# A two-layer graph and expert kernel: zeros in larger pieces, weights and small products later, results of the second experts one step sooner

## The chip, the cores and the metric

The kernel runs on one core of a Trainium2 chip. The metric is the device time of one execution in microseconds. An execution of the kernel before takes 702.63 us as the median of three runs (702.08 to 703.57).

## What is computed

Input are 2,048 rows of 256 numbers and a 2,048 x 2,048 adjacency matrix with few entries. Two layers follow, each a graph step and a step with experts, each added to its input. Cut to what matters:

```python
x = x + L0_gnn(layernorm(x), adj)      # inc = adj + mask / sqrt(count); inc @ x / rowsum(inc)
x = x + L0_ffn(layernorm(x))           # 64 experts, top 2 of sigmoid scores, hidden 128, plus a shared expert
x = x + L1_gnn(layernorm(x), adj, adj) # attention over adj, and adj @ (x @ W), with gates
x = x + L1_ffn(layernorm(x))           # 8 experts, top 2, hidden 256

# L1_ffn, for each token and chosen expert e:
h = relu(x @ W1[e] + b1[e])
y = h @ W2[e] + b2[e]
y = (y - mean(y)) / sqrt(var(y) + 1e-5) * gamma[e] + beta[e]
out = sum(softmax(top2_logits) * y)    # over the two
```

## The kernel before

The program is written engine by engine. Each engine has its own list of steps in hand-made order, and semaphores join them. SyncE (SP) issues nearly all plain DMAs, POOL the row scatters.

**Adjacency stage.** The 16 row tiles of the adjacency matrix (128 x 2048, 1,024 KB each) come in through four buffers (`adj4`). For each, ScalarE makes a mask (`mask_adj`, L619 and L621), VectorE forms the incidence tile (L891, L896) and TensorE multiplies it with the rows (L1434). VectorE then normalises the finished rows (L922, which waits for ScalarE's root of L626, and L925), TensorE transposes them (L1454), forms the expert logits (L1464) and counts ranks (L1477, L1487). POOL picks (L482, L483), and scatters each row into the table `x0_dram`, where every one of the 64 experts of the first layer has its slots (L497). The first 96 rows (`M0`) of each expert's slots must hold zeros where no row is put; `zero_rows` (L315) writes them in eight DMAs of eight experts each, from a zeroed tile of 128 partitions. POOL's first scatter waits for all of them. `zero_piece` (L319) does the same for the table of the second layer, `x1_dram`, in pieces of 8,224 bytes of each of the 128 partitions, sixteen times. Adjacency loads and zeros share SyncE's queue: `next_adj` (L324) waits until VectorE has freed a buffer, issues the load of tile t + 4, then in its steps 0, 1 and 2 three, three and two `zero_rows`, and later one `zero_piece` each. In step 3 it issues three weights (`sw13`, `sw2`, `wgnn`: 512, 256 and 512 KB), needed by the shared expert at the end of the stage.

**First experts.** The shared expert, then 64 experts in steps: TensorE transposes an expert's 96 rows (L1570), forms hidden values (L1576) and the result (L1595); ScalarE gives tanh, VectorE the gate (`gate_h`, L1073) and a copy of the result (`copy_y`, L1081). On VectorE `small_weights` (L996) stands in the adjacency stage: it cuts `b2` into three bf16 parts (L963 to L967) and makes two small operands (L1000, L1001). SyncE stores the cut `b2` behind the adjacency loads, after a wait for `b2_cut_ready`.

**Graph attention**, in steps of TensorE's products (L1676, L1681).

**Second experts.** The 4,096 pairs of token and expert are sorted into 39 tiles of 128 rows (`T1`). For tile t TensorE does `hidden1` (L1739), `rows_in` (L1570) and `down1` (L1750, L1751) into one of four banks; ScalarE copies and applies relu (L802, L810, L817); VectorE takes statistics of the result (L1369, L1377), ScalarE its root (`sd_y`, L821), VectorE the reciprocal (L1360) and the two passes with mean, gamma, deviation and beta (L1364, L1372), and POOL scatters the rows (L579). `down1(t)` waits until tile t - 4 has left its bank (`y_ready`). In the first steps routing for the last row tile is still under way, woven in by hand: VectorE's `choose(last)` (L934, L936), POOL's counts (L486), TensorE's `rank` (L1477, L1487) and `carry` (L1477), and VectorE's `other_tiles` (L1240), a chain of small operations that say which expert each further tile has; TensorE's `spread_tiles` (L1694) needs it. At the end VectorE forms the weights (`weigh1`) and adds the pairs to the rows in 32 operations (L1401).

## Time and profile before

| what | value |
|---|---|
| median of three runs | 702.63 us (702.08 to 703.57) |
| the profiled execution's own time | 703.41 us |
| its span | 701.6 us |
| TensorE busy | 647.4 us, 92% |
| VectorE busy | 488.2 us, 70% |
| ScalarE busy | 333.2 us, 47% |
| POOL busy | 331.7 us, 47% |
| mean granted TensorE clock | 0.979 |
| DMA queue of SyncE | 48,694 packets, 107.88 MB, 47.2% of 16 engines |

The span is the stretch from the first to the last recorded instruction of one execution; the time of an execution holds some 1.8 us more around it. A busy share is an average over stages with different limits, so that what a change in one stage is worth is read from that stage: from what the engine that carries the chain waits for there.

### The profile page before, as it was taken

How to read it: one execution, taken by the hardware profiler on the slowest of the kernel's cores; microseconds unless marked ns; L12 is line 12 of the kernel's file. 1: busy time of each engine (PE TensorE's matmuls, PEld its weight loads, DVE VectorE, ACT ScalarE, POOL GpSimd, SP SyncE). 2: the span in 40 equal slices, each digit the busy share in tenths (PEclk: the TensorE clock that was granted, in tenths of full speed). 3: DMA queues.
4: the chain of work that ended last, by engine and by line, in shares of the span. 5: the costliest groups of instructions: out<-in, count | busy, mean ns of one | idle time of the engine just before them, and what ended most of it. 6: DMA issues, size and time to landing. Idle time of an engine off the chain costs nothing.

```text
span 701.6 us, 15247 instructions
## 1 busy us (share of the span) xinstructions
PE 647.4 (92%) x3993; PEld 567.5 (81%) x3994; DVE 488.2 (70%) x1334; ACT 333.2 (47%) x698; POOL 331.7 (47%) x514
## 2 busy tenths in 40 slices
PE   3998999999999999979999999999999998899970
PEld 3877888888899999868888888888888887688860
DVE  5777888876554545567488778767787654666678
ACT  5945655512333333237634443444344437487860
POOL 2005688885465566600000355554475525655551
PEclk9999999999999999989999999999999999999995
DMA  9999988992699999482083122322223016443357
GB/s 338 239 306 344 320 260 274 395 383 73 185 329 311 289 303 309 140 287 74 2 300 119 61 77 83 128 83 83 76 83 127 23 38 202 123 124 113 89 172 244
DMA packets 61021, 131.66 MB, mean 188 GB/s; under 512 B 9283, under 2 KB 39255, under 8 KB 54566
## 3 DMA queue, kind: packets, MB, share of 16 engines
q1 hardware_dynamic: 48694, 107.88, 47.2%
q0 software_dynamic: 8016, 16.83, 6.7%
q10 hardware_dynamic: 4256, 6.29, 2.6%
q8 instruction: 24, 0.39, 0.2%
q14 instruction: 31, 0.25, 0.1%
HBM read 88.76 MB, written 45.22 MB: 191 GB/s over the span
## 4 chain that ended last, share of the span: by engine, by line
PE 69%; DVE 13%; issue 5%; POOL 4%; DMA 4%; SPq 3%; ACT 2%; ACTq 1%; DVEq 0%; POOLq 0%
PE bank L1681 14%; PE bank L1676 13%; PE bank L1576 8%; PE bank L1434 6%; PE bank L1595 4%; PE bank L1739 4%; PE bank L1750 3%; PE bank L1570 2%; DMA w_sb<-in_adjb 2%; PE banks L1511 2%; PE bank L1647 2%; PE bank L1649 2%; SPq L316 2%; DVE xs L1401 2%; POOL pick_k L483 2%
## 5 line engine op out<-in xcount | busy, mean ns | idle before, releaser
L472 POOL COPY mx<-mxr 128x2 f32 (+1 forms) x29 | 27.7, 955 | 221.5 <-DVE ixr L936 221.4
L1681 PE MATMUL bank<-rowsP,inc_buf 128*128 128x257 f32 x512 | 116.5, 380 | 0.0
L1676 PE MATMUL bank<-rowsQ,adj_buf 128*128 128x258 f32 x512 | 115.0, 382 | 0.0
L1434 PE MATMUL bank<-rowsP,inc_buf 128*128 128x257 f32 x480 | 110.6, 382 | 0.0
L1676 PEld LDWEIGHTS bank<-rowsQ,adj_buf 128*128 128x128 f32 x512 | 95.6, 189 | 13.8
L1681 PEld LDWEIGHTS bank<-rowsP,inc_buf 128*128 128x128 f32 x512 | 95.7, 190 | 13.5 <-issue 0.2
L1434 PEld LDWEIGHTS bank<-rowsP,inc_buf 128*128 128x128 f32 x480 | 88.8, 190 | 11.5
L497 POOL DMA_INDIRECT x_dram<-xio,slot x64 | 65.3, 1020 | 30.8 <-issue 22.2
L525 POOL DMA_INDIRECT pairs_dram<-slbc,idx_t x64 | 60.1, 940 | 41.0 <-DVE slbc L1084 26.7
L579 POOL DMA_INDIRECT pairs_dram<-slbc,idx_t x39 | 39.7, 1017 | 30.7 <-POOL idx_t L572 12.0
L762 ACT ACTIVATE negs<-negs 128x2048 f32<-128x2048 f32 x16 | 30.6, 1911 | 39.9 <-DVE negs L1281 39.9
L1075 DVE SCALAR_TENSOR_TENSOR av<-th,bank 128x96 f32<-128x96 f32 x64 | 16.2, 253 | 39.7 <-ACT th L698 39.7
L1739 PE MATMUL bank<-xT_t,wm 128*128 128x128 f32 x312 | 42.3, 279 | 0.9 <-ACT xT_t L817 0.7
L1739 PEld LDWEIGHTS bank<-xT_t,wm 128*128 128x128 f32 x312 | 38.1, 193 | 6.1 <-issue 1.8
L1288 DVE SCALAR_TENSOR_TENSOR inc_buf<-adj_buf,negs 128x2048 f32<-128x2048 f32 x16 | 36.6, 2288 | 3.4 <-ACT negs L762 3.0
L1281 DVE SCALAR_TENSOR_TENSOR negs<-negs 128x2048 f32<-128x2048 f32 x16 | 36.7, 2292 | 0.6
L633 ACT ACTIVATE xT_t<-bank 128x256 f32<-128x256 f32 x46 | 17.4, 379 | 41.2 <-PE bank L1454 41.2
L1279 DVE TENSOR_TENSOR negs<-slbc,rowsQ 128x2048 f32<-128x2048 f32 x16 | 36.5, 2282 | 0.1
L626 ACT ACTIVATE rsl<-mvl,eps_sb 128x1 f32<-128x1 f32 x32 | 9.4, 294 | 55.5 <-DVE mvl L907 55.5
L1750 PE MATMUL bank<-w_sb,g_t 128*128 x120 | 32.5, 395 | 3.3 <-DVE slbc L1372 3.2
L692 ACT ACTIVATE xT_t<-bank 128x192 f32<-128x192 f32 x64 | 21.0, 330 | 29.2 <-PE bank L1570 21.0
L1576 PE MATMUL bank<-xT_t,wm 128*128 128x96 f32 x256 | 33.9, 275 | 0.3 <-ACT xT_t L692 0.3
(256 smaller groups left out, 1393.5 us busy)
## 6 DMA issues: line engine op xcount, KB each, us to landing
adj_buf<-in_adjb SPq DMA_DIRECT2D x24, 1024.0 KB, 4.8
x_dram<-rowsQ SPq DMA_DIRECT2D x16, 1028.0 KB, 16.0
wm<-in_moe SPq DMA_DIRECT2D x32, 384.0 KB, 3.9
w_sb<-in_moe SPq DMA_DIRECT2D x32, 384.0 KB, 5.1
w_sb<-in_adjb SPq DMA_DIRECT2D x8, 1024.0 KB, 9.7
x_dram<-rowsQ SPq DMA_DIRECT2D x8, 771.0 KB, 15.3
xio<-x_dram SPq DMA_DIRECT2D x64, 96.4 KB, 4.6
adj_buf<-x_dram SPq DMA_DIRECT2D x39, 128.5 KB, 2.4
```

What stands on the lines that cost most here:

```text
L497: pool.indirect_dma_start(out=(x0_dram, x1_dram)[layer], out_offset=bass.IndirectOffsetOnAxis(ap=slot4[:, r, k:k + 1], axis=0), in_=xio[:, ...
L525: pool.indirect_dma_start(out=pairs[0], out_offset=bass.IndirectOffsetOnAxis(ap=idx_t[0:M0, v, 0:1], axis=0), in_=y8[0:M0, v, :], in_offse ...
L579: pool.indirect_dma_start(out=pairs[1], out_offset=bass.IndirectOffsetOnAxis(ap=idx_t[:, v, 0:1], axis=0), in_=y8[:, v, :], in_offset=None ...
L1279: link(dve.tensor_tensor(v(negs[:, :]), slbc[:, bass.ds(t * P, P)].unsqueeze(1).to_broadcast([P, NT, P]), rowsQ[:, :, DA + 3:DA + 4].to_br ...
L1281: dve.scalar_tensor_tensor(out=negs[:, :], in0=negs[:, :], scalar=0.01, in1=negs[:, :], op0=ALU.mult, op1=ALU.min).then_inc(s["exponents_r ...
L1288: dve.scalar_tensor_tensor(out=inc_buf[:, half, :], in0=adj_buf[:, half, :], scalar=0.0, in1=negs[:, :], op0=ALU.not_equal, op1=ALU.mult). ...
L1434: last = pe.matmul(bank[2 + half][:, 0:D + 1], inc_buf[:, half, j * P:(j + 1) * P], rowsP[:, j, 0:D + 1], start=(j == 0), stop=(j == NT - 1))
L1576: last = pe.matmul(bank[2 + half][:, v * P:v * P + n], w[:, v * D + k * P:v * D + (k + 1) * P], xT_t[:, half, k, 0:n], start=(k == 0), sto ...
L1676: last = pe.matmul(bank[2 + half][:, 0:DA], adj_buf[:, half, j * P:(j + 1) * P], rowsQ[:, j, 0:DA], start=(j == 0), stop=(j == NT - 1))
L1681: last = pe.matmul(bank[half][:, 0:D + 1], inc_buf[:, half, j * P:(j + 1) * P], rowsP[:, j, 0:D + 1], start=(j == 0), stop=(j == NT - 1))
L1739: last = pe.matmul(bank[2 + half][:, c * P:(c + 1) * P], w1_t[:, half, k * H1 + c * P:k * H1 + (c + 1) * P], xT_t[:, half, k, :], start=(k ...
L1750: pe.matmul(y_banks[u][:, 0:D], g_t[:, half, k, :], w2_sb[:, bass.ds(e, 1), k * D:(k + 1) * D].rearrange("p a d -> p (a d)"), start=(k == ...
```

## The change

It has five parts. The line numbers of the kernel after are larger by one from L292 on, and by some more where the diff adds lines.

1. `zero_rows` writes the same zeros in the same eight DMAs, but reads them from 12 partitions in place of 96, 2,056 numbers (8,224 bytes) of each, and the same ones for each of the eight experts.
2. The three weights go out behind the last adjacency load and its zeros, in place of in step 3.
3. `small_weights` moves on VectorE from step 5 of the adjacency stage to step 2 of the first experts, and the store of `b2`, with the wait for it, moves on SyncE behind the eight first `load_x`.
4. In the second experts VectorE finishes tile t - 1 in step t where it finished tile t - 2, with a new order inside the step; ScalarE's root of tile t - 2 stands where that of t - 3 stood; the wait for gamma and beta stands one step sooner.
5. On TensorE `rank(last)` moves behind `hidden1(4)` and `rows_in(5)`, and `carry(last)` behind `hidden1(5)` and `rows_in(6)`.

```diff
--- before.py
+++ after.py
@@ -289,6 +289,7 @@
         x1_tiled = x1_dram.rearrange("(t p) d -> t p d", p=P)
         x1_pieces = x1_dram[0:E1 * N, :].rearrange("(b p r) d -> b p (r d)", p=P, r=8)
         FULL = 16 * TOPK * (NT // U)
+        x0_blocks = x0_dram.rearrange("(e q r) d -> e q (r d)", e=E0, r=8)
         x0_tiled = x0_dram.rearrange("(e s) d -> e s d", e=E0)
         CONSTS = 8
 
@@ -313,8 +314,8 @@
                 sp.dma_start(wm8[w], moe0[bass.ds(t, 1), :, :].rearrange("a p n -> (a p) n")).then_inc(wm_in[w], 16)
 
             def zero_rows(b):
-                sp.dma_start(x0_tiled[8 * b:8 * b + 8, 0:M0, :].rearrange("e r d -> r e d"),
-                             zeros[0:M0, 0:8 * DX].rearrange("p (e d) -> p e d", e=8)).then_inc(s["x0_zeroed"], 16)
+                sp.dma_start(x0_blocks[8 * b:8 * b + 8, 0:M0 // 8, :].rearrange("e q n -> q e n"),
+                             zeros[0:M0 // 8, 0:8 * DX].unsqueeze(1).to_broadcast([M0 // 8, 8, 8 * DX])).then_inc(s["x0_zeroed"], 16)
 
             def zero_piece(b):
                 sp.dma_start(x1_pieces[bass.ds(b, 1), :, :].rearrange("a p n -> (a p) n"), zeros[:, 0:8 * DX]).then_inc(s["x1_zeroed"], 16)
@@ -327,15 +328,12 @@
                 if c < 4:
                     for b in range(3 * c, min(3 * c + 3, E0 // 8)):
                         zero_rows(b)
-                    if c == 3:
-                        for dst, src in ((sw13_sb[:, :, :], sw13), (sw2_sb[:, :, :], sw2), (wc_sb[:, :, 0:2 * D], wgnn)):
-                            sp.dma_start(dst, src).then_inc(s["late_in"], 16)
                 else:
                     zero_piece(t - 4)
 
             sweep(sp, next_adj, 0, 4, NT - 4, NT - 4, 4)
-            sp.wait_ge(s["b2_cut_ready"], 1)
-            sp.dma_start(b2_dram.rearrange("k (p c) -> p k c", p=P), b2_cut[:, :, :]).then_inc(s["b2_stored"], 16)
+            for dst, src in ((sw13_sb[:, :, :], sw13), (sw2_sb[:, :, :], sw2), (wc_sb[:, :, 0:2 * D], wgnn)):
+                sp.dma_start(dst, src).then_inc(s["late_in"], 16)
             for w in range(V):
                 load_w(w, w)
             for b in range(NT // 2, NT):
@@ -349,6 +347,8 @@
                 sp.wait_ge(rows_out[r], 16 * TOPK * (NT // U))
             for v in range(V):
                 load_x(v, v)
+            sp.wait_ge(s["b2_cut_ready"], 1)
+            sp.dma_start(b2_dram.rearrange("k (p c) -> p k c", p=P), b2_cut[:, :, :]).then_inc(s["b2_stored"], 16)
 
             def expert_loads0(t, c, i):
                 if within(t + V, E0):
@@ -840,6 +840,7 @@
             relu_h(2, 0, True)
             copy_x1(3, 1, True)
             copy_w1(3, 1, True)
+            sd_y(0, 0)
 
             def expert_step1(t, c, i):
                 if c == NA - 1:
@@ -849,10 +850,10 @@
                     copy_x1(t + 1, (c + 1) % 2, True)
                 if within(t, T1):
                     relu_h(t, c % 2, True)
-                if within(t - 3, T1):
-                    sd_y(t - 3, (c - 3) % U)
-
-            sweep(act, expert_step1, 3, NA - 1, NA - 1 + (T1 - NA) // V * V, T1 + 3, V)
+                if within(t - 2, T1):
+                    sd_y(t - 2, (c - 2) % U)
+
+            sweep(act, expert_step1, 3, NA - 1, NA - 1 + (T1 - NA) // V * V, T1 + 2, V)
             act.wait_ge(s["scores_ready"], 1)
             act.activation(ws[:, 1, :], ws[:, 0, :], ACT.Exp).then_inc(s["scores_exp_ready"], 1)
             for r in range(NT // 2):
@@ -1008,8 +1009,6 @@
                 if within(t - 3, NT):
                     choose(t - 3, c - 3)
                 normalise_row0(t - 2, c - 2)
-                if c == 5:
-                    small_weights()
 
             sweep(dve, aggregation_step, 2, 8, NT, NT, 4, own, 20)
 
@@ -1086,6 +1085,8 @@
             def expert_step0(t, c, i):
                 if within(t, E0):
                     gate_h(t, c % 2, c >= 2)
+                if c == 2:
+                    small_weights()
                 if c == V + 2:
                     shared_gate(5 + i, bank[6], 0, 1)
                 if within(t - 1, E0):
@@ -1353,34 +1354,34 @@
             choose(last - 1, last - 1, 1)
             normalise_row1(last, last)
             def expert_step1(t, c, i):
-                u, w, v = c % U, (c - 2) % U, (c - 2) % V
-                if within(t - 2, T1):
-                    e = dve.value_load(et_row[0:1, bass.ds(t - 2, 1)], min_val=0, max_val=E1 - 1)
-                    dve.wait_ge(m[1]["sd_ready"], t - 1)
-                    dve.reciprocal(att[:, w, 1:2], att[:, w, 0:1]).then_inc(s["y_scaled"], 1)
-                    if c - 2 >= V:
-                        dve.wait_ge(y_out[v], 16 * (i + (c - 2) // V) + PAST)
-
-                    dve.scalar_tensor_tensor(out=y8[:, v, :], in0=y_banks[w][:, 0:D], scalar=mvl[:, w, 0:1], op0=ALU.subtract, op1=ALU.mult,
-                                             in1=gam_bc[:, bass.ds(e, 1), :].rearrange("p a d -> p (a d)")).then_inc(s["y_scaled"], 1)
+                u, w, v = c % U, (c - 1) % U, (c - 1) % V
                 if within(t, T1):
                     dve.wait_ge(m[1]["y_done"], t + 1)
                     passed()
                     dve.bn_stats(st6l[:, c % 2, :], y_banks[u][:, 0:D]).then_inc(s["y_stats_done"], 1)
-                if within(t - 2, T1):
-                    dve.wait_ge(s["y_scaled"], 2 * t - 2)
-                    dve.scalar_tensor_tensor(out=y8[:, v, :], in0=y8[:, v, :], scalar=att[:, w, 1:2], op0=ALU.mult, op1=ALU.add,
-                                             in1=bet_bc[:, bass.ds(e, 1), :].rearrange("p a d -> p (a d)")).then_inc(m[1]["y_ready"], 1)
+                if within(t - 1, T1):
+                    e = dve.value_load(et_row[0:1, bass.ds(t - 1, 1)], min_val=0, max_val=E1 - 1)
+                    dve.wait_ge(m[1]["sd_ready"], t)
+                    dve.reciprocal(att[:, w, 1:2], att[:, w, 0:1]).then_inc(s["y_scaled"], 1)
+                    if c - 1 >= V:
+                        dve.wait_ge(y_out[v], 16 * (i + (c - 1) // V) + PAST)
+
+                    dve.scalar_tensor_tensor(out=y8[:, v, :], in0=y_banks[w][:, 0:D], scalar=mvl[:, w, 0:1], op0=ALU.subtract, op1=ALU.mult,
+                                             in1=gam_bc[:, bass.ds(e, 1), :].rearrange("p a d -> p (a d)")).then_inc(s["y_scaled"], 1)
                 if within(t, T1):
                     dve.wait_ge(s["y_stats_done"], t + 1)
                     passed()
                     dve.bn_aggr(mvl[:, u, :], st6l[:, c % 2, :]).then_inc(m[1]["var_ready"], 1)
+                if within(t - 1, T1):
+                    dve.wait_ge(s["y_scaled"], 2 * t)
+                    dve.scalar_tensor_tensor(out=y8[:, v, :], in0=y8[:, v, :], scalar=att[:, w, 1:2], op0=ALU.mult, op1=ALU.add,
+                                             in1=bet_bc[:, bass.ds(e, 1), :].rearrange("p a d -> p (a d)")).then_inc(m[1]["y_ready"], 1)
 
             expert_step1(0, 0, 0)
             slots(last - 1, last - 1, 1)
+            dve.wait_ge(s["gamma_beta_b2_in"], 32)
             expert_step1(1, 1, 0)
             choose(last, last, 1)
-            dve.wait_ge(s["gamma_beta_b2_in"], 32)
             expert_step1(2, 2, 0)
             slots(last, last, 1)
             dve.tensor_tensor(ws[:, 0, :], mx2[:, :, 1], mx2[:, :, 0], ALU.subtract).then_inc(s["scores_ready"], 1)
@@ -1390,7 +1391,7 @@
                 expert_step1(t, t, 0)
             other_rows()
             dve.wait_ge(s["et_in"], 2)
-            sweep(dve, expert_step1, 7, NA + 2, NA + 2 + (T1 - NA - 2) // V * V, T1 + 2, V)
+            sweep(dve, expert_step1, 7, NA + 2, NA + 2 + (T1 - NA - 2) // V * V, T1 + 1, V)
             weigh1()
             for k, place, signals in ((0, lows, back_in), (1, highs, wm_in)):
                 for t in range(NT):
@@ -1769,14 +1770,14 @@
             hidden1(3, 3, True)
             rows_in(4, 4, 0)
             down1(2, 2)
-            rank(last, last, 1)
             hidden1(4, 0, True)
             rows_in(5, 5, 0)
+            rank(last, last, 1)
             pe.wait_ge(s["max_ready"], 2 * NT)
             down1(3, 3)
-            carry(last, last, 1).then_inc(s["counts_done"], 1)
             hidden1(5, 1, True)
             rows_in(6, 6, 0)
+            carry(last, last, 1).then_inc(s["counts_done"], 1)
             down1(4, 0)
 
             def expert_step1(t, c, i):
```

**SyncE at the start of the adjacency stage.** `x_dram` stands for the table `x0_dram`, `rowsQ` for the zeroed tile, `adj_buf` and `w_sb` for the four adjacency buffers. Before:

```order
L299 DMA adj_buf<-in_adjb 128x2048
L316 DMA x_dram<-rowsQ 96x8x257 x3
L299 DMA adj_buf<-in_adjb 128x2048
L316 DMA x_dram<-rowsQ 96x8x257 x3
L299 DMA w_sb<-in_adjb 128x2048
L316 DMA x_dram<-rowsQ 96x8x257 x2
L299 DMA w_sb<-in_adjb 128x2048
L332 DMA sw_sb<-in_sw 128x1024
L332 DMA sw_sb<-in_sw 128x512
L332 DMA wc_sb<-in_wgnn 128x2x512
```

The change:

```order
L300 DMA adj_buf<-in_adjb 128x2048
L317 DMA x_dram<-rowsQ 12x8x2056 x3
L300 DMA adj_buf<-in_adjb 128x2048
L317 DMA x_dram<-rowsQ 12x8x2056 x3
L300 DMA w_sb<-in_adjb 128x2048
L317 DMA x_dram<-rowsQ 12x8x2056 x2
L300 DMA w_sb<-in_adjb 128x2048
```

The eight DMAs stay where they were and have another shape (12 partitions, 8 experts, 2,056 numbers); the three weights are gone from here. They stand now behind the loop, ahead of the first experts' weights (`in_moe`) and eight zero pieces:

```order
L336 DMA sw_sb<-in_sw 128x1024
L336 DMA sw_sb<-in_sw 128x512
L336 DMA wc_sb<-in_wgnn 128x2x512
L314 DMA wm<-in_moe 128x768 x4
L314 DMA w_sb<-in_moe 128x768 x4
L321 DMA x_dram<-rowsQ 128x2056 x8
```

**VectorE in step 1 of the second experts.** `bank` holds the result of a tile, `slbc` the rows made from it; MAX and MAX_INDEX are `choose(last)`. Before:

```order
L1369 BN_STATS st6l<-bank 128x6
L1377 BN_AGGR mvl<-st6l 128x2
L934 MAX mxr<-banks 128x8
L936 MAX_INDEX ixr<-mxr,banks 128x8
L1358 TENSOR_LOAD et_row
L1358 ISA x2
L1360 RECIPROCAL att<-att 128x1
L1364 ISA
L1364 SCALAR_TENSOR_TENSOR slbc<-bank,mvl,inc_buf 128x256
L1369 BN_STATS st6l<-bank 128x6
L1372 ISA
L1372 SCALAR_TENSOR_TENSOR slbc<-slbc,att,inc_buf 128x256
```

The change:

```order
L1361 BN_STATS st6l<-bank 128x6
L1363 TENSOR_LOAD et_row
L1363 ISA x2
L1365 RECIPROCAL att<-att 128x1
L1369 ISA
L1369 SCALAR_TENSOR_TENSOR slbc<-bank,mvl,inc_buf 128x256
L1374 BN_AGGR mvl<-st6l 128x2
L1377 ISA
L1377 SCALAR_TENSOR_TENSOR slbc<-slbc,att,inc_buf 128x256
L935 MAX mxr<-banks 128x8
L937 MAX_INDEX ixr<-mxr,banks 128x8
```

The reciprocal and the two passes over tile 0 stood behind `choose(last)`, in step 2, and stand ahead of it now, in step 1.

**TensorE at the last rank and carry.** `L1739` (`L1740` after) is `hidden1`, `L1570` (`L1571`) `rows_in`, `L1477` with `L1487` (`L1478`, `L1488`) is `rank`, and the single `L1477` (`L1478`) is `carry`. Before:

```order
L1477 MATMUL banks<-cnt,rest_b 128x8
L1487 MATMUL banks<-cnt,tri_b 128x8
L1739 MATMUL bank<-xT_t,wm 128x128 x4
L1570 MATMUL bank<-ident,adj_buf 128x128 x2
L1745 TENSOR_LOAD et_row
L1745 ISA x2
L1750 ISA
L1750 MATMUL banks<-w_sb,g_t 128x256
L1750 ISA
L1750 MATMUL banks<-w_sb,g_t 128x256
L1751 ISA
L1751 MATMUL banks<-mask,ones_b 128x256
```

The change:

```order
L1740 MATMUL bank<-xT_t,wm 128x128 x4
L1571 MATMUL bank<-ident,adj_buf 128x128 x2
L1478 MATMUL banks<-cnt,rest_b 128x8
L1488 MATMUL banks<-cnt,tri_b 128x8
L1746 TENSOR_LOAD et_row
L1746 ISA x2
L1751 ISA
L1751 MATMUL banks<-w_sb,g_t 128x256
L1751 ISA
L1751 MATMUL banks<-w_sb,g_t 128x256
L1752 ISA
L1752 MATMUL banks<-mask,ones_b 128x256
```

`rank` stood ahead of `hidden1(4)` and stands behind it and `rows_in(5)`; `carry` moves by one such pair too.

## Rows read from the trace of the kernel before

**Rows 1.** The page, part 4: the chain that ended last, by engine.
```profile
PE 69%; DVE 13%; issue 5%; POOL 4%; DMA 4%; SPq 3%; ACT 2%; ACTq 1%; DVEq 0%; POOLq 0%
```

**Rows 2.** Waits of TensorE, 30 to 165 us: waited for, us, times, longest.
```profile
PE bank L1454 <- DVE xio L925: 4.2, 3, 1.5
```

**Rows 3.** Timeline of TensorE: start, us, operation, idle before it and its releaser.
```profile
56.98 0.41 PE L1454 MATMUL bank<-ident,xio 128*128 128x128 f32 x2 [1.15 <-DVE xio L925]
...
67.29 0.41 PE L1454 MATMUL bank<-ident,xio 128*128 128x128 f32 x2 [1.47 <-DVE xio L925]
```

**Rows 4.** Timeline of ScalarE, the same columns.
```profile
51.98 1.91 ACT L619 ACTIVATE mask<-w_sb 128x2048 bf16<-128x2048 f32 x1 [3.56 <-DMA w_sb<-in_adjb]
...
62.30 1.91 ACT L619 ACTIVATE mask<-w_sb 128x2048 bf16<-128x2048 f32 x1 [3.82 <-DMA w_sb<-in_adjb]
```

**Rows 5.** Timeline of SyncE's queue: start and duration of DMA issues.
```profile
21.16 0.33 SPq L299 DMA_DIRECT2D adj_buf<-in_adjb  x1
...
45.18 4.89 SPq L299 DMA_DIRECT2D w_sb<-in_adjb  x1
50.12 3.56 SPq L332 DMA_DIRECT2D sw_sb<-in_sw  x2
```

**Rows 6.** Line L299, issues of 21.16 and of 45.18 apart: time to landing.
```profile
DMA to landing us min/median/max: 6.2/6.2/6.2
...
DMA to landing us min/median/max: 17.0/17.0/17.0
```

**Rows 7.** Stretches: busy PE, PEld, DVE, ACT, POOL (instructions), PEclk, DMA share, GB/s.
```profile
36.00:44.00 8.00, 6.46 (x45) 5.42 (x44) 6.67 (x10) 5.31 (x9) 0.00 (x0) 1.00 1.06 325
...
132.00:156.00 24.00, 23.14 (x143) 20.19 (x143) 19.55 (x49) 5.76 (x15) 21.16 (x25) 1.00 1.02 412
156.00:160.00 4.00, 4.00 (x24) 3.56 (x23) 1.12 (x5) 0.64 (x3) 2.43 (x5) 1.00 0.42 142
```

**Rows 8.** Timeline of TensorE in the second experts.
```profile
596.91 0.18 PE L1487 MATMUL banks<-cnt,tri_b 128*128 128x8 bf16 x1 [1.71 <-POOL cnt L486]
...
602.47 1.03 PE L1750 MATMUL bank<-w_sb,g_t 128*128 x4
...
607.52 1.80 PE L1750 MATMUL bank<-w_sb,g_t 128*128 x4 [2.80 <-DVE slbc L1372]
```

**Rows 9.** Timeline of VectorE in the second experts, columns as before.
```profile
593.53 0.17 DVE L934 MAX8 mxr<-banks 128x8 f32<-128x8 f32 x1
...
601.29 0.13 DVE L1243 TENSOR_SCALAR toti<-banks 128x8 int32<-128x8 f32 x1
...
605.17 0.21 DVE L1258 TENSOR_SCALAR et_cols<-et_cols,tile_no 128x1 f32<-128x1 f32 x1
```

**Rows 10.** A stretch behind the pause, columns of rows 7.
```profile
608.00:612.00 4.00, 4.00 (x19) 2.42 (x18) 2.72 (x11) 0.58 (x1) 2.68 (x5) 0.60 0.10 35
```

**Rows 11.** Timelines of ScalarE and of VectorE in the tail.
```profile
679.94 0.29 ACT L821 ACTIVATE att<-mvl,eps_sb 128x1 f32<-128x1 f32 x1 [1.46 <-DVE mvl L1377]
681.71 0.29 ACT L821 ACTIVATE att<-mvl,eps_sb 128x1 f32<-128x1 f32 x1 [1.47 <-DVE mvl L1377]
682.02 1.28 ACT L857 ACT_TABLE_LOAD   x1
...
684.23 0.48 DVE L1372 SCALAR_TENSOR_TENSOR slbc<-slbc,att,inc_buf 128x256 f32<-128x256 f32 x1
...
686.13 6.42 DVE L1401 SCALAR_TENSOR_TENSOR xs<-xT,wts,xs 128x256 f32<-128x256 f32 x16
```

**Rows 12.** Timeline of TensorE: first use of the late weights.
```profile
163.34 2.03 PE L1511 MATMUL bank<-xT,sw_sb 128*128 128x128 f32 x16
```

**Rows 13.** Timeline of VectorE: first of the small products.
```profile
67.06 0.17 DVE L963 CAST b_cut<-b_flat 128x16 bf16<-128x16 f32 x1
```

**Rows 14.** Timeline of VectorE in the first experts.
```profile
186.83 0.25 DVE L1075 SCALAR_TENSOR_TENSOR av<-th,bank 128x96 f32<-128x96 f32 x1 [0.62 <-ACT th L698]
```

**Rows 15.** Timeline of POOL, taking up the last choice.
```profile
594.67 0.18 POOL L472 COPY mx<-mxr 128x2 f32<-128x2 f32 x1
```


## The prediction

> **What bounds the kernel now.** The chain that ended last comes first: TensorE carries 69% of it, DMA and SyncE's queue 7% [rows 1]. It is a TensorE program with a few holes, and only holes can be won. So I looked at what TensorE waits for, stage by stage. In the adjacency stage it waits three times, 4.2 us in all, for VectorE's normalised rows (L925) [rows 2]; the two late ones stand ahead of the transposes at 56.98 and 67.29 [rows 3]. Behind them is ScalarE: its mask of an adjacency tile (L619) starts 3.56 and 3.82 us late, as the tile has not landed [rows 4]. SyncE's queue shows why. Its issues take microseconds there, 4.89 for the load at 45.18, since the queue is full [rows 5]; that load lands 17.0 us later, and the one at 21.16, ahead of the zeros, after 6.2 [rows 6]. While the queue writes zeros in pieces of 1,028 bytes it moves 325 GB/s at best, against 412 where it writes the later zeros in pieces of 8,224 bytes [rows 7]. The second of TensorE's steps here is 10.3 us (56.98 to 67.29); a step's own work is that less its hole of 1.47 and what trails it, some 8.7. Both holes with the half microseconds that follow come to about 3.5 us, my reading of the starts of the twelve steps behind.
>
> The next holes are in the second experts: TensorE waits 1.71 us at 596.91 for POOL's counts and 2.80 us at 607.52 for VectorE's result of tile 2 (L1372) [rows 8]. VectorE had that result late because it did the tile tables first, 601.29 to 605.38, 4.1 us [rows 9]. The granted clock from 608 to 612 is 0.60, four fifths of the stretch at 1.2 GHz, right behind the pause of 2.80 us [rows 10]. The last is the tail: VectorE's last result ends at 684.71, the weights follow, and the 32 sums (L1401) start at 686.13 [rows 11]; the end follows from there.
>
> **The change, part by part.** *Zeros of the first experts.* Each of the eight DMAs still moves 789,504 bytes, now as 96 pieces from 12 partitions, not 768 from 96. From the landing of the load ahead of them (27.3) to that of the third load behind (62.2), the queue did eight zero DMAs and three loads of 1,048,576 bytes. At 412 GB/s a load is 2.5 us, so a zero DMA is (34.9 - 7.6)/8 = 3.4 us. At 412 GB/s it would be 1.9. Those are the ends; I take 2.6, the middle, since fewer partitions can keep fewer engines busy. The Trainium skill, "DMA: Bandwidth & Descriptors", section "Why a DMA increments its semaphore by 16 and not by 1", says that a copy uses the largest number of engines up to 16 that divides its outer dimension, here 12; by 12 of 16 engines it would be 2.6 as well. At 2.6 the load for the mask of 51.98 lands at 27.3 + 6 x 2.6 + 2 x 2.5 = 47.9, and ScalarE is free for it at 51.98 - 3.56 = 48.4. The next lands at 27.3 + 20.8 + 7.6 = 55.7; ScalarE was free at 58.5, with the first hole gone at 57. Both waits go. I take **-3.0 us** of the 3.5, since POOL's routing, nearly as long as a step, is late next; ends -3.6 and -1.5.
>
> *Three weights.* 1,280 KB leave the full queue at 50.12 [rows 5] and go in behind the last adjacency load; TensorE uses them at 163.34 [rows 12]. At 412 GB/s they are 3.2 us, ahead of the first experts' weights and eight zero pieces. That queue is full to 156 us and at 0.42 behind it [rows 7]; it would empty some 3 us later. POOL's last scatters share it; the next routing step, which waits for VectorE anyway, covers them. **+0.2**, ends 0 and +0.5.
>
> *Small products.* Seven operations of 0.17 to 0.2 us, from 67.06 [rows 13], 1.3 us in all, leave VectorE's adjacency stage and stand between gate_h(2) and copy_y(1), near 186 us. VectorE idles 0.6 us in each step there, waiting for ScalarE's tanh [rows 14], so 0.7 us is uncovered, once, and part of it lies in TensorE's slack to the gate: **+0.3**, ends 0 and +1.3. The store of b2 on SyncE waits for these products, with load_x(8) and load_w(8) queued behind it. They slip by 1 to 3 us and serve experts eight steps of 1.5 us ahead: nothing.
>
> *Second experts' results one step sooner, and the two routing products later.* VectorE finishes tile t-1 in step t. Tile 2 is then done ahead of the tile tables, near 600.6, and down(6) waits for nothing: 2.80 us. The slow clock goes too: down(6) took 1.80 where down(5) took 1.03 [rows 8], 0.8 us. The wait of 1.71 is not simply covered. TensorE now does hidden(4) and rows_in(5), 1.4 us, ahead of that rank; but VectorE finishes tile 0 between bn_stats(1) and choose(last), so the MAX of 593.53 comes some 1.1 us later (a reciprocal and two passes over 256 columns). POOL took its result up only at 594.67 [rows 15], some half a microsecond after it was there. And the wait for gamma and beta now stands ahead of that MAX; no row shows their landing. 1.71 becomes about 1.0. Sum: 2.8 + 0.8 + 0.7 = 4.3. TensorE's spread_tiles needs the tile tables, which begin after tile 2 near 601 and end near 605, less early than TensorE; that takes back 0.3. **-4.0**, ends -4.9 and -2.8. If the cover in the steady steps went, VectorE's earlier waits for ScalarE would show; TensorE has four result banks there, so nothing.
>
> *Tail.* In the last tiles VectorE and ScalarE take turns, 1.77 us a step (679.94 to 681.71) [rows 11], and one turn is dropped: the last result ends near 682.8. ScalarE's table load of 1.28 and its Exp move with its last root and are done by then. 686.13 becomes 684.3: **-1.8**, ends -2.4 and -1.2.
>
> Sum: -3.0 + 0.2 + 0.3 - 4.0 - 1.8 = **-8.3 us**, ends -10.9 and -3.7. The profiled execution took 703.4 (span 701.6, 1.8 around it) and would take 695.1. It lies 0.8 over the median of the runs, 702.6, which gives **694.3**; this case's own range is 691.5 to 699.
>
> **The rivals.** *A door for twelve partitions.* The 412 GB/s is from all 128 partitions. If neighbours share a way out, four of them one sixteenth, twelve have 3/16 of 412 = 77 GB/s: 10.2 us a zero DMA, 81.8 for eight. The last load lands at 27.3 + 81.8 + 7.6 = 116.7, not 62.2; TensorE stands 54.5 us longer, in pieces, and the -3.0 is lost: 702.6 + 54.5 - 5.3 = 751.8. It decides above 2.7 us a zero DMA (the first load late), and turns the stage into a loss above 3.4. For it: zeros from 96 partitions never passed 325 GB/s [rows 7]. Against: small pieces alone would do that too. The Trainium skill, "SBUF — State Buffer", section "Door 1: The DMA port swizzle (why [64,N] ≈ [32,N])", says outright that four consecutive partitions share one of 16 ports, of 27.2 GB/s each; by its 81.6 GB/s eight DMAs would be 77 us and the kernel about 747. That is the rule that speaks against this change, and no row of this profile settles it. 0.37. The bound beyond it, every partition alone with 1/128 of 412 GB/s, is 20 us a DMA and 833 for the kernel; I leave it out, as the 96 partitions did better than 3/4 of 412.
>
> *Half a door.* Twice that width, 5.1 us each: the last load at 75.7, 13.5 late: 702.6 + 13.5 - 5.3 = 710.8. 0.06.
>
> *Little is won.* The loads come no earlier, because small pieces were not what slowed the queue; and in the second experts the wait only moves: the MAX late by 1.1 and by another for beta, so the counts and the tables late by 1.5. What is left is the tail: 702.6 - 1.8 + 0.5 + 0.8 = 702.1. 0.05. Against it: a step in which the queue moved 412 GB/s of zeros, and POOL's cover.
>
> **How the numbers follow.** The forecast has 0.52. Some 0.2%, 1.4 us, is what a measurement can tell from no change. Faster is the forecast's 0.52; the last rival gives 0.04 of same and 0.01 of slower, the doors 0.43, so slower 0.44. Both signs hold the chance, so the range reaches both: from 691.5 to 756, the door's 751.8 with the 4.0 of the second experts lost as well.
>
> **What would show it.** Right: zero DMAs that land 2.6 us apart, no wait of ScalarE's mask over 1 us, 8.7 us steps from the first, no 2.8 us hole at down(6) with the clock at 1.00 behind it, the sums some 8 us earlier. Wrong: zero DMAs 10 us apart (5 for half a door) and a TensorE idle for tens of microseconds before 120; or a hole over 1.5 us at the last rank, with VectorE's MAX behind a wait.

## The result, and the profile after

The changed kernel takes 750.79 us (median of five runs, 750.56 to 752.34) against 703.47 for the kernel before (five runs): a ratio of 1.0683, with a 95% interval of 1.0668 to 1.0699. It is **47 us slower**. The forecast was 694.3 us; the rival with a door for twelve partitions came to 751.8.

The chain that ended last (part 4 of the page) has DMA where it had little [rows 1]:

```profile
PE 67%; DVE 11%; DMA 8%; issue 5%; ACT 3%; POOL 3%; another core or an unknown queue 2%; ACTq 1%; SPq 0%; DVEq 0%; POOLq 0%
```

Time to landing of three adjacency loads (line L300, issued at 26.92, 42.16 and 53.23):

```profile
DMA to landing us min/median/max: 30.4/30.4/30.4
...
DMA to landing us min/median/max: 46.6/46.6/46.6
...
DMA to landing us min/median/max: 56.9/56.9/56.9
```

They land at 57.3, 88.8 and 110.1, behind three, six and all eight of the zero DMAs; in the kernel before the last of them took 17.0 us and landed at 62.2 [rows 6]. The load ahead of the zeros landed at 21.15 + 5.1 = 26.2, some 1.1 us sooner than before (27.3). The queue did eight zero DMAs and three loads of 2.5 us in 110.1 - 26.2 = 83.9 us: (83.9 - 7.6)/8 = **9.5 us for a zero DMA**, 83 GB/s, where I had put 2.6 us. TensorE stands still three times (timeline, idle in brackets) [rows 3]:

```profile
62.27 0.69 PE L1455 MATMUL bank<-ident,xio 128*128 128x128 f32 x2 [15.08 <-DVE xio L926]
...
93.78 0.66 PE L1455 MATMUL bank<-ident,xio 128*128 128x128 f32 x2 [21.24 <-DVE xio L926]
...
115.21 0.66 PE L1455 MATMUL bank<-ident,xio 128*128 128x128 f32 x2 [9.85 <-DVE xio L926]
```

These are 46.2 us of standing, in place of 2.6 us. ScalarE and POOL show who waits for whom (waits of both, 20 to 200 us) [rows 4]:

```profile
ACT mask L619 <- DMA w_sb<-in_adjb: 39.5, 2, 24.8
...
ACT mask L619 <- DMA adj_buf<-in_adjb: 17.5, 1, 17.5
...
POOL x_dram L497 <- DMA x_dram<-rowsQ: 36.1, 1, 36.1
```

Stretches, in the columns of [rows 7]:

```profile
28.00:44.00 16.00, 14.46 (x98) 12.55 (x97) 11.76 (x13) 8.03 (x12) 0.00 (x0) 1.00 0.82 97
...
76.00:92.00 16.00, 0.00 (x0) 0.00 (x0) 0.00 (x0) 3.17 (x2) 0.00 (x0) 0.50 0.74 123
92.00:108.00 16.00, 11.58 (x56) 9.51 (x56) 7.39 (x16) 1.95 (x6) 0.00 (x0) 0.77 0.81 127
```

In these stretches the DMA share is 0.74 to 0.82 while the queue moves 97 to 127 GB/s. Before, from 36 to 44 us, it was 1.06 at 325 GB/s [rows 7]: three quarters of the share, with some third of the bytes. So a busy DMA row does not tell the rate. The granted clock is 0.50, 1.2 GHz all through, in the stretch in which TensorE does nothing, and 0.77 in the one in which it starts again. The waits of TensorE grew by 46.2 - 2.6 = 43.6 us and the stage by 49.9; of the 6.3 us between them most is the slow clock: the 480 matmuls with the incidence tiles (L1435, L1434 before) are busy 116.4 us in place of 110.6.

By landmarks of TensorE and VectorE, in single profiled executions: the first experts begin at 230.31 (before: 180.38), **+49.9**; from there to the first expert tables of the second layer (L1695, before L1694) 394.3 in place of 393.2, **+1.1** (+0.9 of it among the 64 experts, where the small products now stand); from the last logits (643.52; before 592.49) to the weights of the pairs (732.23; before 684.63) 88.7 in place of 92.1, **-3.4**. Together 47.6 of the 47.7 by which the span grew.

The second experts, timeline of TensorE [rows 8]:

```profile
648.78 0.18 PE L1488 MATMUL banks<-cnt,tri_b 128*128 128x8 bf16 x1 [1.44 <-POOL cnt L486]
...
657.13 0.82 PE L1695 MATMUL banks<-ident,et_cols 128*1 128x128 f32 x6
660.29 1.16 PE L1740 MATMUL bank<-xT_t,wm 128*128 128x128 f32 x8 [2.35 <-ACT xT_t L817]
```

The 2.80 us at down(6) are gone; the rank's wait is 1.44 for 1.71; and hidden(8) has a **new wait of 2.35 us**, for ScalarE's copy of the rows. ScalarE's timeline ahead of that copy:

```profile
654.86 0.62 ACT L810 ACTIVATE g_t<-bank,b_sb 128x128 f32<-128x128 f32 x2 [0.39 <-issue]
658.48 0.29 ACT L821 ACTIVATE att<-mvl,eps_sb 128x1 f32<-128x1 f32 x1 [2.99 <-DVE mvl L1374]
659.34 0.63 ACT L802 ACTIVATE wm<-w_sb 128x512 f32 x1 [0.57 <-issue]
659.88 0.36 ACT L817 ACTIVATE xT_t<-bank 128x256 f32<-128x256 f32 x1
```

ScalarE stood 2.99 us for VectorE's statistics of tile 4 (L1374), which come behind the tile tables (VectorE, 652.84 to 657.07) and the first of the two passes over tile 3; the copy for tile 8 stands behind that root in ScalarE's order. VectorE's choice and the tail [rows 9, 11]:

```profile
645.68 0.17 DVE L935 MAX8 mxr<-banks 128x8 f32<-128x8 f32 x1
...
732.23 0.17 DVE L1269 TENSOR_SCALAR ws<-ws 128x16 f32<-128x16 f32 x1
...
733.73 6.42 DVE L1402 SCALAR_TENSOR_TENSOR xs<-xT,wts,xs 128x256 f32<-128x256 f32 x16
```

### The profile page after: what moved, and what is told of

It reads as the page before. It is cut to its first block, busy times and chain, and to the rows that moved or that the text cites. A ratio compares the mean times of both kernels' runs of the same rounds, so it can differ in the third digit from the quotient of the medians.

```text
span 749.3 us, 15247 instructions
## 1 busy us (share of the span) xinstructions
PE 652.7 (87%) x3993; PEld 571.3 (76%) x3994; DVE 494.8 (66%) x1334; ACT 332.4 (44%) x698; POOL 332.3 (44%) x514
## 4 chain that ended last, share of the span: by engine, by line
PE 67%; DVE 11%; DMA 8%; issue 5%; ACT 3%; POOL 3%; another core or an unknown queue 2%; ACTq 1%; SPq 0%; DVEq 0%; POOLq 0%
PE bank L1682 13%; PE bank L1677 12%; PE bank L1435 7%; PE bank L1577 7%; DMA w_sb<-in_adjb 6%; PE bank L1740 4%; PE bank L1596 4%; PE bank L1751 2%; PE bank L1571 2%; PE banks L1512 2%; PE bank L1648 2%; PE bank L1650 2%; DVE xs L1402 1%; PE bank L1455 1%
## 5 line engine op out<-in xcount | busy, mean ns | idle before, releaser
L1682 PE MATMUL bank<-rowsP,inc_buf 128*128 128x257 f32 x512 | 116.5, 380 | 0.0
L1435 PE MATMUL bank<-rowsP,inc_buf 128*128 128x257 f32 x480 | 116.4, 397 | 0.0
L1682 PEld LDWEIGHTS bank<-rowsP,inc_buf 128*128 128x128 f32 x512 | 95.6, 189 | 13.7 <-issue 0.2
L1435 PEld LDWEIGHTS bank<-rowsP,inc_buf 128*128 128x128 f32 x480 | 93.1, 199 | 13.3
L497 POOL DMA_INDIRECT x_dram<-xio,slot x64 | 67.4, 1053 | 60.3 <-DMA x_dram<-rowsQ 36.1
L1455 PE MATMUL bank<-ident,xio 128*128 128x128 f32 x96 | 20.2, 295 | 53.3 <-DVE xio L926 48.7
L1455 PEld LDWEIGHTS bank<-ident,xio 128*128 128x128 f32 x96 | 12.9, 148 | 60.7 <-issue 36.9
L1740 PE MATMUL bank<-xT_t,wm 128*128 128x128 f32 x312 | 42.2, 278 | 3.3 <-ACT xT_t L817 3.1
L1740 PEld LDWEIGHTS bank<-xT_t,wm 128*128 128x128 f32 x312 | 37.9, 192 | 8.9 <-ACT xT_t L817 3.6
L923 DVE RECIPROCAL rsl<-rsl 128x1 f32<-128x1 f32 x16 | 2.4, 150 | 51.2 <-ACT rsl L626 51.2
```

The costliest lines, as they stand in the source:

```text
L497: pool.indirect_dma_start(out=(x0_dram, x1_dram)[layer], out_offset=bass.IndirectOffsetOnAxis(ap=slot4[:, r, k:k + 1], axis=0), in_=xio[:, ...
L1435: last = pe.matmul(bank[2 + half][:, 0:D + 1], inc_buf[:, half, j * P:(j + 1) * P], rowsP[:, j, 0:D + 1], start=(j == 0), stop=(j == NT - 1))
L1455: last = pe.transpose(bank[4 + half][:, c * P:(c + 1) * P], rows[:, c * P:(c + 1) * P], ident[:, :])
L1682: last = pe.matmul(bank[half][:, 0:D + 1], inc_buf[:, half, j * P:(j + 1) * P], rowsP[:, j, 0:D + 1], start=(j == 0), stop=(j == NT - 1))
L1740: last = pe.matmul(bank[2 + half][:, c * P:(c + 1) * P], w1_t[:, half, k * H1 + c * P:k * H1 + (c + 1) * P], xT_t[:, half, k, :], start=(k ...
```

## The experiments

### The zeros alone, and all but the zeros

`e1_old_zeros` is the change with `zero_rows` as before; `e2_zeros_alone` is the kernel before with only the new `zero_rows`.

```diff
-                sp.dma_start(x0_tiled[8 * b:8 * b + 8, 0:M0, :].rearrange("e r d -> r e d"),
-                             zeros[0:M0, 0:8 * DX].rearrange("p (e d) -> p e d", e=8)).then_inc(s["x0_zeroed"], 16)
+                sp.dma_start(x0_blocks[8 * b:8 * b + 8, 0:M0 // 8, :].rearrange("e q n -> q e n"),
+                             zeros[0:M0 // 8, 0:8 * DX].unsqueeze(1).to_broadcast([M0 // 8, 8, 8 * DX])).then_inc(s["x0_zeroed"], 16)
```

> The change with the old zeros (96 partitions, 1,028-byte pieces); the other four parts stay. Theory (a door for twelve partitions makes the whole loss): the loss goes and what the other parts win stays, 698 to 701 us, the load behind the last zeros lands near 62 again. Rival (the late weights, the products or the new order cost part of it): over 706.

> The kernel before with only the zeros changed. Theory: loads behind the zeros land near 57, 89 and 110 as in the changed kernel, and the time is the changed kernel's plus what the other parts win, 752 to 756 us. Rival (zeros and late weights only cost together): under 745.

Measured: e1 699.76 us, a ratio of 0.9964 to before (0.9954 to 0.9975), and the last load at 61.2; e2 753.17 us, 1.073 (1.0706 to 1.0753), its loads landing at 57.5, 88.9 and 110.3. The whole loss is in that one statement, and the other four parts together win 2.5 us. Both rivals fall. The load behind all the zeros (issued at 45.62 in e1, 53.43 in e2), first of e1, then of e2:

```profile
DMA to landing us min/median/max: 15.6/15.6/15.6
...
DMA to landing us min/median/max: 56.8/56.8/56.8
```

### How many partitions, and which

`e3` and `e4` write the same zeros in the same 8,224-byte pieces with twelve DMAs, one piece for each of the 64 experts, each from a partition of its own (POOL's first scatter waits for twelve of them in place of eight; that line is left out):

```diff
-                sp.dma_start(x0_blocks[8 * b:8 * b + 8, 0:M0 // 8, :].rearrange("e q n -> q e n"),
-                             zeros[0:M0 // 8, 0:8 * DX].unsqueeze(1).to_broadcast([M0 // 8, 8, 8 * DX])).then_inc(s["x0_zeroed"], 16)
+                sp.dma_start(x0_blocks[:, b, :], zeros[32:96, 0:8 * DX]).then_inc(s["x0_zeroed"], 16)   # e4: zeros[0:64, ...]
...
-                    for b in range(3 * c, min(3 * c + 3, E0 // 8)):
+                    for b in range(4 * c, min(4 * c + 4, M0 // 8)):
```

> The change with the same zeros in the same 8,224-byte pieces, but read from 64 partitions (32 to 95), twelve DMAs of one piece for each of the 64 experts. Theory (the reading side limits, by the partitions read): all the zeros take 15 to 20 us of queue in place of 76, the last load lands by 52, no late mask, 694 to 698 us. Rival (large pieces or the writing side are slow): 730 or more.

> As e3, read from partitions 0 to 63. Theory A (only the number of partitions counts): the same time as e3 within 0.3%. Theory B (partitions 32 apart share a door, those 64 apart do not; so half the doors of e3): the zeros take twice as long, about 29 us, the last load lands near 62, 698 to 702 us.

`e5` keeps the form of the change, with 24 partitions and pieces of half the size:

```diff
-        x0_blocks = x0_dram.rearrange("(e q r) d -> e q (r d)", e=E0, r=8)
+        x0_blocks = x0_dram.rearrange("(e q r) d -> e q (r d)", e=E0, r=4)
...
-                             zeros[0:M0 // 8, 0:8 * DX].unsqueeze(1).to_broadcast([M0 // 8, 8, 8 * DX])).then_inc(s["x0_zeroed"], 16)
+                             zeros[0:M0 // 4, 0:4 * DX].unsqueeze(1).to_broadcast([M0 // 4, 8, 4 * DX])).then_inc(s["x0_zeroed"], 16)
```

> The change with zeros from 24 partitions in pieces of 4,112 bytes, the same eight DMAs. Theory (doors: twelve partitions gave 83 GB/s, so 24 give 166): 4.75 us for each zero DMA, the last load lands near 26 + 38 + 8 = 72 in place of 110, 750.8 - 38 = 713 us. Rival (what slows is that one partition is read eight times, or 12 engines): as the change, 745 or more. Half a microsecond a DMA off either way is 4 us.

Time to landing of the load behind all the zeros (issued at 43.05 in e3, 45.86 in e4, 43.04 in e5), first of e3:

```profile
DMA to landing us min/median/max: 7.9/7.9/7.9
```

of e4:

```profile
DMA to landing us min/median/max: 16.3/16.3/16.3
```

of e5:

```profile
DMA to landing us min/median/max: 26.4/26.4/26.4
```

The price of the zeros from these landings, each time (last landing - landing ahead of the zeros - 7.6 us for three loads):

| zeros from | pieces | load ahead, load behind land at | all zeros | rate | time of the kernel | ratio to before |
|---|---|---|---|---|---|---|
| 0 to 11 (the change) | 8,224 B | 26.2, 110.1 | 76.3 us | 83 GB/s | 750.79 | 1.0683 (1.0668 to 1.0699) |
| 0 to 23 (e5) | 4,112 B | 27.2, 69.5 | 34.7 us | 182 GB/s | 710.08 | 1.0101 (1.0084 to 1.0118) |
| 0 to 63 (e4) | 8,224 B | 27.2, 62.1 | 27.3 us | 231 GB/s | 700.92 | 0.9979 (0.9962 to 0.9996) |
| 32 to 95 (e3) | 8,224 B | 27.6, 51.0 | 15.8 us | 400 GB/s | 698.37 | 0.9948 (0.9929 to 0.9967) |
| 0 to 95 (before) | 1,028 B | 27.3, 62.2 | 27.3 us | 231 GB/s | 702.5 | 1 |
| 0 to 95 (e1) | 1,028 B | 27.4, 61.2 | 26.2 us | 241 GB/s | 699.76 | 0.9964 (0.9954 to 0.9975) |

Each row moves the same 6.3 MB, and all but that of the kernel before have the other four parts of the change, so the time to set them against is that of e1. Large pieces are not slow, and neither is the writing side: e3 writes them at 400 GB/s. What counts is where they are read. Twice the partitions give twice the rate (83, 182), though both read each partition eight times in one DMA, so it is not the repeating either; and 64 partitions give 231 or 400 GB/s, by nothing but their position. Theory A of e4 falls and B stands. So partitions 0 to 31 and 32 to 63 share what limits them, and 32 to 63 and 64 to 95 do not. That four neighbours share one way out, as the rival had it, is not shown: a way out of 6.9 GB/s for each partition (83/12), shared with the one 32 further on, would by an estimate give 83, 166, 221 and 443 GB/s, about as near to what was measured. A run that reads every fourth partition would tell the two apart; none was made. The stretches say the same; e4, in the columns of [rows 7]:

```profile
28.00:36.00 8.00, 8.00 (x54) 7.13 (x53) 5.11 (x4) 6.64 (x6) 0.00 (x0) 1.00 0.96 244
36.00:44.00 8.00, 6.46 (x45) 5.41 (x45) 6.67 (x10) 5.25 (x9) 0.00 (x0) 1.00 1.00 311
```

and e3:

```profile
28.00:36.00 8.00, 8.00 (x56) 7.13 (x54) 4.95 (x4) 6.79 (x6) 0.00 (x0) 1.00 1.01 425
36.00:44.00 8.00, 6.46 (x45) 5.45 (x44) 6.67 (x10) 5.25 (x9) 0.00 (x0) 1.00 1.02 416
```

The kernel's time follows the landing: e3 has no late mask, and e4 has the two of the kernel before. e5 came out 3 us faster than its 713, as its zeros took 34.7 us in place of 38. The position explains only a part of the old zeros' price. Two thirds of their bytes come from partitions 0 to 63; at the 231 GB/s of e4 these take 18.2 us, an estimate from the table, and the old zeros took 26 to 27. Some 8 to 9 us are left to something else, the small pieces perhaps. No run settles it, since none read 1,028-byte pieces from 32 to 95.

### The second experts, one part at a time

`e6_step_sooner_alone` is the kernel before with VectorE and ScalarE of the second experts as changed; `e7_routing_alone` has only the two products of TensorE moved.

```diff
             down1(2, 2)
-            rank(last, last, 1)
             hidden1(4, 0, True)
             rows_in(5, 5, 0)
+            rank(last, last, 1)
...
             down1(3, 3)
-            carry(last, last, 1).then_inc(s["counts_done"], 1)
             hidden1(5, 1, True)
             rows_in(6, 6, 0)
+            carry(last, last, 1).then_inc(s["counts_done"], 1)
```

> The kernel before with VectorE and ScalarE of the second experts as in the change (results one step sooner), nothing else. Theory (the change's wait for xT_t of 2.35 us at hidden(8) is VectorE's wait moved: ScalarE's root of tile 4 waits in order for statistics that come behind the tile tables): the 2.80 us at down(6) goes, a wait of 2 us or more at hidden(8) comes; tail 1.9 us sooner, clock kept; 2.5 to 4 us faster than before. Rival (the wait comes from the two routing products): no wait at hidden(8), 4.5 us or more faster.

> The kernel before with only TensorE's rank(last) and carry(last) moved. Theory: the rank's wait of 1.71 us falls to about 0.4, but down(6) still waits for tile 2, whose VectorE work stands behind the same chain, and takes the gain back: within 0.5 us of before. Rival (the routing chain itself sets when the tables are ready): 1 us or more faster.

Measured: e6 702.38 us, a ratio of 0.9996 (0.9982 to 1.001): **nothing**. e7 701.31 us, 0.9972 (0.9961 to 0.9984), 2 us faster. Both theories missed, and e7's rival held: the routing chain itself sets when the tables are ready. TensorE's waits in e6:

```profile
597.76 0.19 PE L1488 MATMUL banks<-cnt,tri_b 128*128 128x8 bf16 x1 [3.93 <-POOL cnt L486]
...
611.10 1.16 PE L1740 MATMUL bank<-xT_t,wm 128*128 128x128 f32 x8 [1.33 <-ACT xT_t L817]
```

and in e7:

```profile
596.32 0.18 PE L1487 MATMUL banks<-cnt,tri_b 128*128 128x8 bf16 x1 [0.60 <-POOL cnt L486]
...
605.84 1.12 PE L1750 MATMUL bank<-w_sb,g_t 128*128 x4 [2.15 <-DVE slbc L1372]
```

In e6 the rank waits 3.93 us where it waited 1.71. VectorE's MAX comes 3.44 us behind the start of the logits in place of 1.04, and there is no product in front of the rank to cover it. Only some 1.1 of these 2.4 us are tile 0's results ahead of the MAX. The rest is the wait for gamma and beta, which the change put ahead of it too. VectorE's timeline in e6, and in e1:

```profile
592.71 0.43 DVE L1361 BATCH_NORM_STATS2 st6l<-bank 128x6 f32<-128x256 f32 x1 [2.55 <-DMA inc_buf<-in_beta]
...
593.40 0.43 DVE L1361 BATCH_NORM_STATS2 st6l<-bank 128x6 f32<-128x256 f32 x1 [1.50 <-DMA inc_buf<-in_beta]
```

Beta lands 9.8 us after its issue in e6, 8.8 in e1 and 8.7 in e3. e1, e4, e5 and e6 wait for it there; in the profiled executions of the change, of e3 and of e8 VectorE waits for TensorE's result instead. So part of e6's loss comes and goes with that landing, and the profile of the change does not have it; in e1 the rank waits 1.95 us. In e7 that wait is 0.60, and down(6) still waits 2.15. So the two parts belong together. The step sooner puts 1.1 us on the routing chain, more where beta is late, and the two products are its cover. In e6 alone the stretch from the last logits to hidden(8) is 1.6 us longer than before, and the one from there to the weights 2.3 us shorter. From the last logits to the weights of the pairs it is 92.1 us before, 91.5 in e6, 90.9 in e7 and 88.7 with both.

### Where the middle's gain went

`e8_root_later` is e3 with one root of ScalarE one step later; `e9_choice_first` is e8 with VectorE's choice of the last row tile ahead.

```diff
+                if c == 7:
+                    sd_y(4, 0)
-                if within(t - 2, T1):
+                if c != 6 and within(t - 2, T1):
                     sd_y(t - 2, (c - 2) % U)
...
+            choose(last, last, 1)                      # e9
             dve.wait_ge(s["gamma_beta_b2_in"], 32)
             expert_step1(1, 1, 0)
-            choose(last, last, 1)                      # e9
```

> e3 with ScalarE's root of tile 4 moved behind the copies for tile 8 (one step later), nothing else. Theory: the wait at hidden(8) goes, 1.5 to 2.5 us faster than e3, about 696. Rival (something else, the tile tables themselves, holds TensorE there): as e3, 698.4.

> e8 with VectorE's choice of the last row tile put ahead of tile 0's results and of the wait for gamma and beta. Theory: VectorE's MAX comes 1.6 us sooner, POOL takes it up 0.6 us sooner (its own work is in front), the rank's wait of TensorE falls by 0.6; 0.3 to 0.8 us faster than e8. Rival (the rank's wait is covered or taken back by the tile tables): within 0.3 us of e8.

Measured: e8 697.85 us, 0.9939 (0.9925 to 0.9952), e9 696.10 us, 0.9906 (0.9891 to 0.992). TensorE's wait in e8:

```profile
609.22 1.16 PE L1741 MATMUL bank<-xT_t,wm 128*128 128x128 f32 x8 [1.44 <-ACT xT_t L816]
```

and its two in e9:

```profile
595.39 0.18 PE L1489 MATMUL banks<-cnt,tri_b 128*128 128x8 bf16 x1 [1.04 <-POOL cnt L485]
...
608.35 1.16 PE L1741 MATMUL bank<-xT_t,wm 128*128 128x128 f32 x8 [1.46 <-ACT xT_t L816]
```

In e8 the wait at hidden(8) is gone, but hidden(9) waits 1.44: the root of tile 5 is now the first that stands in front of a copy, and VectorE is still working off three tiles behind the tables. The theory was half right. The root in ScalarE's order is where the wait shows: moved, it shows one tile on. That it consists of the 4.1 us of tables is read from VectorE's timeline; no run shortened them. The stretch from the last logits to the weights is 88.9 us in e3, 87.7 in e8 and 87.1 in e9. Of the gains, e8 over e3 is within what the two intervals leave open; e9 over e8, 1.75 us on the same chip, is over twice what was expected, and only 0.4 us of it stands in the rank's wait (1.04 for 1.45). e9 also takes the choice out of the wait for beta, which e8's profiled execution did not have; other executions of e8 may have had it. That is not shown.

### The two small moves

`e10_weights_alone` and `e11_products_alone` are the kernel before with one of them each, as in the change (for e11 the store of `b2` too); `e12_products_back` is e9 with the products where they were:

```diff
                 normalise_row0(t - 2, c - 2)
+                if c == 5:
+                    small_weights()
...
-                if c == 2:
-                    small_weights()
```

> The kernel before with only the three weights behind the adjacency loads. Theory: the load of tile 8 (landed 69.53) no longer queues behind them, no late mask there, 0.3 to 1 us won in the adjacency stage; the longer queue at the end costs 0.2: 0 to 1 us faster. Rival (the queue at the end is late for POOL's scatters): up to 1 us slower.

> The kernel before with only the small products and the store of b2 moved. Theory: the adjacency stage wins up to 1 us, since the seven operations stood in the chain of late tiles; the first experts lose 0.2 us at the products and 0.3 to 0.6 at the tenth step, whose rows SyncE loads late behind the wait for them. Within 0.5 us of before. Rival (nothing is won in the adjacency stage): 0.7 us slower or more.

> e9 with the small products back in VectorE's adjacency step 5 (the store of b2 stays behind the loads of rows). Theory: with the loads on time VectorE has the 1.3 us there, or loses up to 0.5; the first experts win 0.8: 0.3 to 0.8 us faster than e9, about 695.6. Rival (POOL's chain behind VectorE sets the adjacency stage, so the 1.3 us show in full): 0.5 us slower than e9.

Measured: e10 702.66 us, a ratio of 1.0002 (0.9993 to 1.001); e11 703.74, 1.0015 (1.0003 to 1.0027), 1 us slower; e12 695.43, 0.9902 (0.9886 to 0.9918). In e10 the load of tile 8 lands at 63.7 in place of 69.5 and no mask waits for it, yet the time is the same. Its first experts begin at 179.55, but with the adjacency stage as before they begin at 180.38, 178.82 (e6) and 179.74 (e7), so one profile can't show a gain of this size there. The queue is then full to 160 us (a share of 0.98 from 156 to 160, where it was 0.42 [rows 7]), and no wait came of it that the trace shows. e11 lost what its theory named; the gain beside it does not show (first experts at 179.66, within the same spread). One step of the first experts is longer by 0.2 us, and the tenth waits for its rows. From the first to the last expert's transpose e11 takes 110.02 us, against 109.14 before; the runs with the products where they were (e2, e6, e7, e10, e12) have 109.1 to 109.2, all with the products moved 109.6 to 110.2. Timeline of TensorE in e11:

```profile
194.35 0.39 PE L1570 MATMUL bank<-ident,xio 96*128 96x96 f32 x2 [0.44 <-DMA xio<-x_dram]
```

e12 against e9 is 0.7 us in the medians of two sets, which overlap: unclear by the time alone. The traces have 109.13 us for 109.90 among the experts, and the first of them begins at 177.50 for 177.32. e12 is the **fastest kernel here**, 6.9 us under the kernel before: zeros in large pieces from partitions 32 to 95, weights late, step sooner with root 4 later and the choice first, the products where they were.

## Why the prediction was wrong, point by point

**Zeros of the first experts: the step that failed.** The term "I take 2.6, the middle" is 9.5 us for a zero DMA. It came from ends of 1.9 and 3.4, of which the upper was the price of the very form that the change removes; nothing excluded a higher one, and the rival with the door had 10.2 and 20. Twelve of sixteen engines, from which 2.6 followed as well, would be three quarters of 412 GB/s, 309; measured were 83. So the term's range was no range, and its -3.0 us became +49.9. The cause is of the kind that the rival named, a limit on the side that is read. e1 and e2 put all of the loss in that statement, and e3, e4 and e5 in the number and position of the partitions that are read. The Trainium skill's rule ("SBUF — State Buffer", section "Door 1: The DMA port swizzle (why [64,N] ≈ [32,N])") is that four neighbouring partitions are on one of 16 ports of 27.2 GB/s, and partitions 32 apart on the same one; an estimate from it is 82, 163, 218 and 435 GB/s for the four forms. Measured were 83, 182, 231 and 400, so the traces agree to within some 12%, though the four neighbours are not shown by themselves. I gave it 0.37 because no row spoke for or against, and preferred a middle of two rows from which the case could not be read. A rule with measured numbers behind it, against no row at all, deserved the larger half.

**The rival's sum** was 751.8 for 750.8, and that close by luck: the last load at 116.7 (110.1 measured) and TensorE's delay of 54.5 (49.9); its -5.3 for all other parts was too much (-2.5 in e1), so an error of 4.6 us and one of 2.8 met.

**The gain of 3.0 with the loads on time** was right in its place and too large in size. In e3 both late holes of the rows before are gone and the steps from the third on take 8.6 to 8.7 us, as forecast. e3 begins the first experts at 177.38 for 180.38, which looks like the 3.0, but other profiles of the same adjacency stage have 178.82 and 179.74 (e6, e7). Against e1, which differs in the zeros alone, e3 is 1.4 us faster in the median (698.37 for 699.76).

**Three weights**, +0.2 forecast, 0.0 measured (e10): right. **Small products**, +0.3 forecast with ends 0 and +1.3, +1.0 measured (e11). "Nothing" for the loads behind the store of `b2` was wrong: the rows of the tenth step came 0.4 us late, since SyncE, held for the products until 186.18, issued them only at 188.21 (184.81 before). Some 0.9 us of the 1.0 lies among the 64 experts (110.02 for 109.14), 0.2 and 0.4 of it at these two places.

**Middle of the second experts**, -4.0 forecast, -1.6 measured (from the last logits to hidden(8), 18.4 to 16.8 us). The 2.80 at down(6) went and, in this profile, the clock kept 1.00 through the stretch, as forecast; in e1, the rank's wait of 1.95 is followed by 0.50 from 600 to 604 us. "down(6) waits for nothing" came true. What failed is counting its 2.80 us as won: I followed the result banks and left out ScalarE's order, in which the root of tile t - 2 stands ahead of the copies of the next tiles. One step sooner, that root waits for VectorE behind its tables, and the wait came back as 2.35 us at hidden(8). The rank's wait was put at 1.0 and is 1.44. The MAX was late by 1.1 us, counted from the start of the logits (2.16 us in place of 1.04), as forecast. The wait for gamma and beta, which the last rival had, was no more than a risk in the change's profile and 1.4 to 2.6 us of VectorE in e1, e4, e5 and e6.

**Tail**, -1.8 forecast: from hidden(8) to the weights 71.9 us for 73.8, -1.9. Right.

**Could a hole of tens of microseconds be told from the profile of before?** Not from a row. From a small test, one DMA that reads twelve partitions, it could; e2 is nearly that.

## What to carry to other kernels

Before giving a DMA larger pieces, count the partitions that it reads and where they lie: here 12 neighbours gave 83 GB/s, 64 from 0 on 231, and 64 from 32 on 400, at the same size of piece. When a price has no row, take its upper end from the worst mechanism that nothing excludes, not from the form that is being replaced. And when an engine's work is moved a step sooner, walk through every engine's order behind it: a wait that leaves one consumer shows up at the next in-order one.

## What the runs showed of the hardware

The rate of the DMAs that read the zeroed tile went by the partitions read: 83 GB/s from 0 to 11, 182 from 0 to 23, 231 from 0 to 63 and 400 from 32 to 95. A queue that is held by this looks busy: a share of 0.82 at 97 GB/s, against 1.01 at 425 in e3. TensorE's granted clock was 1.00 through the stretch with the 2.35 us wait of the changed kernel (656 to 664 us), and 0.60 behind the 2.80 us wait of the kernel before [rows 10]; e7, with 2.15 us at the same place, had 0.65 from 608 to 612. Stretches of the change, then of e7:

```profile
656.00:660.00 4.00, 1.93 (x13) 1.07 (x11) 3.44 (x15) 0.95 (x3) 1.84 (x5) 1.00 0.63 171
660.00:664.00 4.00, 3.71 (x27) 3.49 (x28) 2.79 (x11) 3.42 (x11) 2.87 (x5) 1.00 0.19 68
...
608.00:612.00 4.00, 4.00 (x21) 3.68 (x21) 1.24 (x6) 1.07 (x4) 2.98 (x5) 0.65 0.30 98
```

The length of the pause alone does not tell which of the two it is; what else does is left open.
